# Causal masks in an attention block: from TensorE products to a VectorE add and GpSimd selects

## The edit

- The 256 + 256 mask products on PE, their bf16 tiles and the bf16 identity go.
- The maximum of a block that holds the diagonal is one DVE instruction, which adds a 512-wide fp32 mask to the scores in PSUM, writes them back and accumulates the maximum; other blocks keep the plain reduction.
- The main scores stay unmasked through the exponential. Pool sets the high and the low part of the probabilities to zero above the diagonal, with two selects of 128 x 128, after DVE has made the low part; the value products of those blocks wait for Pool.
- The ring of probability blocks grows from 4 to 5 and the value products run 3 slots behind instead of 2.
- Pool's other work is cut in pieces and placed at fixed slots between the masks. To make room in SBUF the raw weights are loaded into the place of their low part, and the turned half of the rotary embedding has one buffer of 512 columns instead of two.

```diff
+LOWEST = -3e38
...
-        self.ring = 4
-        self.lag = 2
+        self.ring = 5
+        self.lag = 3
...
-        ident16 = keep("ident16", [P, P], BF16)
-        mask_main = keep("mask_main", [P, P], BF16)
-        mask_max = keep("mask_max", [P, P], BF16)
...
+        rot = att("rot", [P, HALF], F32)
+        mask_max = att("mask_max", [P, HALF], F32)
...
-            diag = k1 == (qt + 1) * P
-            bank = max_bank(n)
-            mm = pe.matmul(bank[:, 0:k1 - k0], qst[0:96, j % 4, qt * P:(qt + 1) * P], kst[0:96, j % 4, k0:k1],
-                           start=True, stop=True)
-            if diag:
-                mm = pe.matmul(bank[:, k1 - k0 - P:k1 - k0], ident16[:], mask_max[:], start=False, stop=True,
-                               skip_group_check=True)
-            mm.then_inc(SA.max_ready, 1)
+            pe.matmul(max_bank(n)[:, 0:k1 - k0], qst[0:96, j % 4, qt * P:(qt + 1) * P], kst[0:96, j % 4, k0:k1],
+                      start=True, stop=True).then_inc(SA.max_ready, 1)
...
-            _, k0, k1, col = HA.max[i]
+            qt, k0, k1, col = HA.max[i]
             dve.wait_ge(SA.max_ready, HA.items * hb + n + 1)
-            dve.tensor_reduce(m_part[:, j % 2, col:col + 1], max_bank(n)[:, 0:k1 - k0], AX.X,
-                              ALU.max).then_inc(SA.max_used, 1)
+            scores, to = max_bank(n)[:, 0:k1 - k0], m_part[:, j % 2, col:col + 1]
+            if k1 == (qt + 1) * P:
+                dve.tensor_tensor_reduce(out=scores, in0=scores, in1=mask_max[:, HALF - (k1 - k0):HALF], scale=1.0,
+                                         scalar=LOWEST, op0=ALU.add, op1=ALU.max, accum_out=to).then_inc(SA.max_used, 1)
+            else:
+                dve.tensor_reduce(to, scores, AX.X, ALU.max).then_inc(SA.max_used, 1)
...
-            diag = q0 == kt * P
             bank = main_bank(u)
-            mm = pe.matmul(bank[:, 0:q1 - q0], kst[:, j % 4, kt * P:(kt + 1) * P], qst[:, j % 4, q0:q1],
-                           start=True, stop=True)
-            if diag:
-                mm = pe.matmul(bank[:, 0:P], ident16[:], mask_main[:], start=False, stop=True, skip_group_check=True)
-            mm.then_inc(SA.st_ready, 1)
+            pe.matmul(bank[:, 0:q1 - q0], kst[:, j % 4, kt * P:(kt + 1) * P], qst[:, j % 4, q0:q1],
+                      start=True, stop=True).then_inc(SA.st_ready, 1)
...
+        def masks_before(k):
+
+            return sum(HA.main[i % HA.n][0] * P == HA.main[i % HA.n][1] for i in range(k))
+
+        MASKS = masks_before(HA.slots)
+
+        def pool_mask(pool, g, k):
+
+            kt, q0, q1 = HA.main[k % HA.n]
+            u = HA.slots * g + k
+            if q0 != kt * P:
+                return
+            pool.wait_ge(SA.lo_done, u + 1)
+            for s in range(2):
+                diagonal = phl[s][:, u % HA.ring, 0:P]
+                last = pool.affine_select(out=diagonal, in_=raw(diagonal), compare_op=ALU.is_ge, fill=0.0,
+                                          base=0, pattern=[[1, P]], channel_multiplier=-1)
+            last.then_inc(SA.masked, 1)
...
-            pe.wait_ge(SA.lo_done, u + 1)
+            if q0 == kt * P:
+                pe.wait_ge(SA.masked, MASKS * g + masks_before(k + 1))
+            else:
+                pe.wait_ge(SA.lo_done, u + 1)
...
+        ROPE_POOL_AT = ((2, 4, 6), (9, 11, 13), (16, 18, 20), (23, 25, 27))
+        ADAPTER_ZERO, RESULT_ADD, RESULT = 6, 8, 14
+        WEIGHTS_POOL_AT = ((21, 22, 24), (33, 34, 35), (42, 43, 44))
+        WEIGHTS, STACKS = (15, 26, 36), (27, 29, 39, 1)
+        DENOMINATORS, STORE, ADAPTER_STORE = 4, 18, 41
...
-        def pool_a_rope(pool, g, i):
+        def pool_a_rope(pool, g, i, step):
             n, p, cols = rope_count(g, i), i // 2, slice(i % 2 * HALF, (i % 2 + 1) * HALF)
-            pool.wait_ge(turned, n)
-            pool.tensor_tensor(turn[:, cols], turn[:, cols], cos[:, cols], ALU.mult).then_inc(cos_done, 1)
-            pool.wait_ge(cos_done, n)
-            pool.wait_ge(sin_done, n)
-            pool.tensor_tensor(turn[:, cols], turn[:, cols], rot[:, cols], ALU.add).then_inc(rope_done, 1)
-            pool.wait_ge(SA.src_hi, n)
-            pool.tensor_tensor(src[p][1][:, cols], turn[:, cols], raw(src[p][0][:, cols]), ALU.subtract).then_inc(SA.src_lo, 1)
-
-        def sp_a_weights(sp, g, p, first=False):
-
-            n = 3 * g + p
-            if not first:
-                sp.wait_ge(SA.w_lo, n)
-            sp.dma_start(wq_raw[:], w_qkv[g, p]).then_inc(SA.w_in, 16)
+            if step == 0:
+                pool.wait_ge(turned, n)
+                pool.tensor_tensor(turn[:, cols], turn[:, cols], cos[:, cols], ALU.mult).then_inc(cos_done, 1)
+            elif step == 1:
+                pool.wait_ge(cos_done, n)
+                pool.wait_ge(sin_done, n)
+                pool.tensor_tensor(turn[:, cols], turn[:, cols], rot[:], ALU.add).then_inc(rope_done, 1)
+            else:
+                pool.wait_ge(SA.src_hi, n)
+                pool.tensor_tensor(src[p][1][:, cols], turn[:, cols], raw(src[p][0][:, cols]),
+                                   ALU.subtract).then_inc(SA.src_lo, 1)
...
+        def sp_a_weights(sp, g, p):
+
+            if g:
+                sp.wait_ge(SA.proj_done, proj_count(g - 1, (Q1, K1, V1)[p]))
+                if p:
+                    sp.wait_ge(akv_mm, 2 * (g - 1) + p)
+            sp.dma_start(wq_raw[p][:], w_qkv[g, p]).then_inc(SA.w_in[p], 16)
...
-            pool_a_rope(pool, g + 1, 0)
-            if not first:
-                a_result_add(pool, g - 1)
-            pool_a_rope(pool, g + 1, 1)
-            if not first:
-                a_result(pool, g - 1)
-            for i in (2, 3):
-                pool_a_rope(pool, g + 1, i)
-            for p in range(3):
-                if more >= 2:
-                    pool_a_weights(pool, g + 2, p)
+            for k in range(HA.slots):
+                pool_mask(pool, g, k)
+                for i, at in enumerate(ROPE_POOL_AT):
+                    if k in at:
+                        pool_a_rope(pool, g + 1, i, at.index(k))
+                if k == RESULT_ADD and not first:
+                    a_result_add(pool, g - 1)
+                if k == RESULT and not first:
+                    a_result(pool, g - 1)
+                for p, at in enumerate(WEIGHTS_POOL_AT):
+                    if k in at and more >= 2:
+                        pool_a_weights(pool, g + 2, p, (at.index(k),))
```

More of the change, by code:

```diff
@@ L200, in build_program @@
         y_out = att("y_out", [VROW, 2, HALF], F32)
-        rot = att("rot", [P, T], F32)
+        assert att.at <= over_w
+        att = Region(over_w)
         over_tables = att.at
-        assert over_tables == over_w
         cos = att("cos", [P, T], F32)
         sin = att("sin", [P, T], F32)
-        wq = [att.split(f"wq{p}", [P, CC, P]) for p in range(3)]
-        wq_raw = att("wq_raw", [P, CC, P], F32)
+        wq, wq_raw = [], []
+        for p in range(3):
+            wq.append(att.split(f"wq{p}", [P, CC, P]))
+            wq_raw.append(Region(att.at - CC * P * 4)(f"wq_raw{p}", [P, CC, P], F32))
+        rot = att("rot", [P, HALF], F32)
+        mask_max = att("mask_max", [P, HALF], F32)
         assert att.at == over_w + (2 * T + 7 * CC * P) * 4
@@ L313, in __init__ @@
                 self.y_rows = [sem(f"{n}y_rows{i}") for i in range(2)]
-                self.aux = sem(f"{n}aux")
-                self.w_in, self.w_hi, self.w_lo = sem(f"{n}w_in"), sem(f"{n}w_hi"), sem(f"{n}w_lo")
+                self.aux, self.masked = sem(f"{n}aux"), sem(f"{n}masked")
+                self.w_in = [sem(f"{n}w_in{i}") for i in range(3)]
+                self.w_hi, self.w_lo = sem(f"{n}w_hi"), sem(f"{n}w_lo")
                 self.proj_done, self.raw_in = sem(f"{n}proj_done"), sem(f"{n}raw_in")
                 self.src_hi, self.src_lo = sem(f"{n}src_hi"), sem(f"{n}src_lo")
-                self.v_hi, self.v_lo, self.fill = sem(f"{n}v_hi"), sem(f"{n}v_lo"), sem(f"{n}fill")
+                self.v_hi, self.v_lo = sem(f"{n}v_hi"), sem(f"{n}v_lo")
                 self.aug_in = [sem(f"{n}aug_in{i}") for i in range(2)]
@@ L470, in sp_start @@
             sp_load_x(sp, x_in.rearrange("(t p) c -> p t c", p=P))
-            sp_a_weights(sp, 0, 0, first=True)
+            sp_a_weights(sp, 0, 0)
             sp.dma_start(at_raw[:], adapter).then_inc(at_in, 16)
@@ L486, in pool_start @@
             pool.memset(ident[:], 0.0).then_inc(c_set, 1)
-            pool.memset(mask_main[:], 0.0).then_inc(c_set, 1)
             pool.memset(mask_max[:], 0.0).then_inc(c_set, 1)
             pool.memset(raw(ak_cur[:]), 0.0).then_inc(c_set, 1)
-            pool.wait_ge(c_set, 4)
+            pool.wait_ge(c_set, 3)
             row_minus_column = dict(base=0, pattern=[[-1, P]], channel_multiplier=1)
@@ L493, in pool_start @@
                                **row_minus_column).then_inc(c_set, 1)
-            pool.affine_select(out=mask_main[:], in_=mask_main[:], compare_op=ALU.is_ge, fill=MASKED,
```

(83 more changed lines are left out.)

## The program it belongs to

```python
q = _apply_rope(q, cos, sin)
k = _apply_rope(k, cos, sin)
scores = jnp.einsum('bhqd,bhkd->bhqk', q, k) / jnp.sqrt(jnp.asarray(hd, x.dtype))
causal = jnp.tril(jnp.ones((T, T), bool))
scores = jnp.where(causal, scores, jnp.asarray(-jnp.inf, x.dtype))
attn = jax.nn.softmax(scores, axis=-1)
y = jnp.einsum('bhqk,bhkd->bhqd', attn, v)
```

## The kernel as it stood

| before | |
|---|---|
| time, median of 3 runs (lowest to highest) | 1154.26 us (1153.21 to 1220.25) |
| the profiled execution: its time, and its span | 1152.12 us, 1150.3 us |
| busy PE, DVE, ACT, Pool | 1057.8, 750.8, 569.3, 308.2 us |
| mask products L587 and L653, 256 each: busy | 60.4 and 59.9 us |
| DVE maximum L613, 384 of them: busy, and idle before | 211.7 us, 163.6 us |
| Pool, rotary product, rotary sum, one result product: mean of one | 1776, 1286, 2395 ns |
| span of the 8 cores | 1142.2 to 1150.3 us |

### Profiler output for the unedited kernel

One profiled execution on the slowest core, in us unless ns is written; L12 is line 12 of the kernel. 1 busy time (PEld: TensorE's weight loads), 2 busy tenths in 40 slices (PEclk: granted clock), 3 DMA queues, 4 the chain that ended last, 5 costly groups with the idle time before them and its releaser, 6 DMA issues.

```text
span 1150.3 us, 15898 instructions; the slowest of 8 cores (1142.2 to 1150.3 us)
## 1 busy us (share of the span) xinstructions
PE 1057.8 (92%) x5560; PEld 798.7 (69%) x5560; DVE 750.8 (65%) x1570; ACT 569.3 (49%) x1175; POOL 308.2 (27%) x189
## 2 busy tenths in 40 slices
PE   2988999999999999999999977789998999998858
PEld 2766677767777777777777745558885888886747
DVE  7754767767767767767777669962575235726752
ACT  3503767666666666666676665681213010216710
POOL 2113343442433524425325102050042000013310
PEclk9989999999999999999999997899998999997979
DMA  7042143243152252333323252428202003115100
GB/s 221 19 101 71 29 107 77 70 109 85 55 134 63 70 122 58 101 94 80 102 68 79 66 118 56 150 83 293 74 1 73 1 1 128 74 49 129 39 1 37
DMA packets 39469, 94.49 MB, mean 82 GB/s; under 512 B 13502, under 2 KB 14558, under 8 KB 39390
## 3 DMA queue, kind: packets, MB, share of 16 engines
q1 hardware_dynamic: 39102, 92.43, 29.4%
q0 software_dynamic: 288, 1.05, 0.3%
HBM read 47.09 MB, written 10.44 MB: 50 GB/s over the span
## 4 chain that ended last, share of the span: by engine, by line
PE 73%; DVE 12%; DMA 5%; SPq 4%; issue 3%; ACT 3%; POOL 2%; ACTq 0%; DVEq 0%; POOLq 0%
PE banks L798 16%; PE banks L1817 14%; PE banks L699 8%; PE banks L584 5%; PE banks L650 5%; PE banks L450 2%; DVE m_part L613 2%; PE banks L2051 2%; PE banks L1807 2%; PE banks L2156 2%; PE banks L1237 2%; DVE prob_lo L678 2%; PE banks L825 2%; PE banks L2125 1%; SPq L636 1%
## 5 line engine op out<-in xcount | busy, mean ns | idle before, releaser
L613 DVE TENSOR_REDUCE m_part<-banks 128x1 f32<-128x512 f32 (+3 forms) x384 | 211.7, 553 | 163.6 <-PE banks L584 80.8
L662 ACT ACTIVATE banks<-banks 128x512 f32<-128x512 f32 (+3 forms) x384 | 184.4, 480 | 160.8 <-PE banks L653 82.4
L678 DVE TENSOR_TENSOR prob_lo<-banks,prob_hi 128x512 fp32r<-128x512 f32 (+3 forms) x384 | 209.6, 546 | 15.3 <-ACT prob_hi L671 14.4
L671 ACT CAST prob_hi<-banks 128x512 fp32r<-128x512 f32 (+3 forms) x384 | 185.1, 482 | 8.3
L584 PE MATMUL banks<-kst,qst 96*128 96x512 f32 (+3 forms) x384 | 154.7, 405 | 6.8 <-DVE m_row_lo L605 2.5
L650 PE MATMUL banks<-qst,kst 98*128 98x512 f32 (+3 forms) x384 | 138.4, 361 | 9.6 <-DVE prob_lo L678 7.4
L798 PE MATMUL banks<-xt_hi,wq_hi 128*128 128x512 f32 x336 | 139.5, 415 | 1.2 <-DVE vst L905 1.2
L699 PE MATMUL banks<-prob_hi,vst 128*66 128x512 f32 (+3 forms) x384 | 134.6, 351 | 5.5 <-ACT y_out L714 4.0
L798 PE MATMUL banks<-xt_hi,wq_lo 128*128 128x512 f32 x336 | 136.3, 406 | 0.0
L798 PE MATMUL banks<-xt_lo,wq_hi 128*128 128x512 f32 x336 | 135.9, 404 | 0.0
L699 PE MATMUL banks<-prob_lo,vst 128*66 128x512 f32 (+3 forms) x384 | 130.9, 341 | 0.0
(11 more groups left out here) (276 smaller groups left out, 1972.9 us busy)
## 6 DMA issues: line engine op xcount, KB each, us to landing
wq_raw<-w_qkv_dram SPq DMA_DIRECT2D x24, 512.0 KB, 4.0
X<-x_in_dram SPq DMA_DIRECT2D x8, 1024.0 KB, 10.2
qst<-srcq_hi SPq DMA_DIRECT2D x64, 128.0 KB, 2.4
kst<-srck_hi SPq DMA_DIRECT2D x64, 128.0 KB, 2.4
w_raw<-w_base_dram SPq DMA_DIRECT2D x12, 512.0 KB, 5.4
qst<-srcq_lo SPq DMA_DIRECT2D x32, 128.0 KB, 2.4
kst<-srck_lo SPq DMA_DIRECT2D x32, 128.0 KB, 2.5
y<-y_out SPq DMA_DIRECT2D x64, 64.0 KB, 2.0
```

Source lines behind the costliest of these rows:

```text
L613: dve.tensor_reduce(m_part[:, j % 2, col:col + 1], max_bank(n)[:, 0:k1 - k0], AX.X, ALU.max).then_inc(SA.max_used, 1)
L662: act.activation(scores, scores, ACT.Exp, scale=SCALE_A).then_inc(SA.exp_done, 1)
L671: act.copy(phl[0][:, u % HA.ring, 0:q1 - q0], main_bank(u)[:, 0:q1 - q0]).then_inc(SA.hi_done, 1)
L678: dve.tensor_tensor(phl[1][:, u % HA.ring, 0:q1 - q0], main_bank(u)[:, 0:q1 - q0], raw(phl[0][:, u % HA.ring, 0:q1 - q0]), ALU.subtract).t ...
```

## Timing with the edit

New time over old: 1.0275, so slower.

| | before | after |
|---|---|---|
| time, median | 1154.37 us (lowest 1153.21) | 1185.82 us (1182.4 to 1188.61, 4 runs) |
| ratio of after to before, 95% interval | | 1.0275 (1.024 to 1.0309) |
| span of the 8 cores | 1142.2 to 1150.3 us | 1175.1 to 1184.3 us |
| busy PE, DVE, ACT, Pool | 1057.8, 750.8, 569.3, 308.2 us | 1038.7, 763.4, 563.8, 437.8 us |
| start of the adapter keys' copy on ACT, first and last of seven | 148.5 and 643.3 us | 146.3 and 678.1 us |

What follows compares the result with a forecast made beforehand. The prediction took PE to set the pace in the first seven groups. From 1154.37 us before, 32 us of mask products gained less 18 to 20 us of stalls left 13 us: 1140 us, range 1125 to 1155.

Steps and rivals of the forecast that it cites:

- What PE is relieved of: Mask products leaving PE, 0.07 us each in the mean, 16 in each of 28 heads: 32 us gained.
- The last group gains nothing: The last group waits on DVE and the adapter, so it gains next to nothing.
- The stalls: PE idle because Pool's sums come late behind masks: some 3 us a group but the last, 18 to 20 in all.
- the four slots 8 to 11: Pool gets four masks, the sum, a rotary product and a rotary sum there: 7.8 us against 6.2 us of slots.
- Slot 11: ACT's rounding of rotated queries and keys waits for Pool's sum, holding up the exponentials: 2 to 3 us PE idle.
- Slot 25: The same wait of ACT's rounding for Pool's sum, holding up the exponentials: 1 us of PE idle.
- The clock: PE taken at full clock in the first seven groups; no term for losing it.
- The opposite side: Stalls and late masks reach 8 us a group, 56 against 32 gained: 1178 us; slower by over 2% had chance 0.07.
- late masks: Pool's masks arriving late for the value products; the third slot of lag was to cover most.
- DVE's maximum: DVE has room for the operand added to the maximum, being busy 110.5 of 150 us.

Runs made afterwards that it cites:

- either the sum: Kernel after the change, with only the rotary sum (slots 4, 11, 18, 25) moved ahead of the mask of its slot: 1180.6 us, 1.0228 of before.
- the weights' pieces: Kernel after the change, with Pool's three pieces of the q weights moved from slots 21, 22, 24 to 29, 31, 32: 1179.6 us, 1.0235 of before.

## Looking back

### Why the prediction was wrong

The prediction was 1140 us, in a range of 1125 to 1155; the kernel took 1185.8 us.

**The main cause.** Pool works in order, and the change put a wait for DVE in front of each mask. Behind these waits stand the rotary sum and the rotary low part of the next group, which ACT, PE and the stack loads need. With those pieces moved ahead of the mask of their slot, and nothing else changed, the kernel took 1137.2 us instead of 1185.8. With the low part alone moved it took 1159.9 us. With the same selects made on a spare tile without the wait it took 1122.9 us (median of three), and with the wait but with nobody waiting for the masks 1183.7 us, once.

**What PE is relieved of: right, a little small.** The prediction put 0.12 us on a mask product behind a wide block, 0.02 us behind a narrow one, 0.07 us in the mean and 32 us on all 448 of seven groups. With the rotary pieces ahead, where the clock is whole, PE is busy 458.2 us in six groups against 490.1 us before: 31.9 us for 384 mask products, 0.083 us each. The assumption that behind a narrow block the weight load would show anyway was wrong for the main blocks: the next product starts 0.06 us after a block of 128 columns, against 0.16 us with the mask product between them.

**The last group gains nothing: consistent.** From the last adapter keys' copy to the end both kernels need the same, 507.0 and 506.2 us.

**The stalls: right in kind, far too small; this step failed.** The prediction read that ACT's rounding would wait for a sum placed behind a mask, and took 2 to 3 us of PE idle in slot 11 and 1 us in slot 25, "some 3 us in each group". In six groups PE's idle time grew by 48.2 us, 8.0 us in each. It also took a slot as 1.55 us, where it was 1.72 us in the mean, so that the four slots 8 to 11, into which Pool's 7.8 us of work had to go, were 6.9 us and not 6.2. What was missed or mis-sized:

- Slot 11 was put at 2 to 3 us and cost 0.9 us, in five of the six groups. ACT waited up to 2.9 us for the sum there, and only the end of that reached PE, by way of DVE's low part. With the rotary pieces ahead of the masks this wait of PE was gone.
- Slot 25 was put at 1 us and cost 2.7 us on the average (18.6 us in 7 groups, 3.0 at most). Not the exponentials but the copy of the adapter keys, next in ACT's order, is what PE waits for there.
- The rotary low part of slot 27 was not looked at. It waits for DVE's block 27 (3.90 us in the trace), and the loads of the next group's first stack start after it. PE waited 12.6 us for them in 7 groups, and with this piece alone moved 25.9 us came back, the clock's share included.
- What DVE loses to Pool was not in the sum. The rotary product with the sine table took 1518 ns instead of 692, and 9.1 us of PE's new idle time in six groups stand within 1 us of the end of a lengthened one. That these waits come from it is read from the trace; no run took it away alone. Moving the rotary pieces did not: 10.4 us were left.
- The waits behind slot 4, 7.1 us in six groups, were not foreseen and stay with the rotary pieces ahead of the masks (7.0 us) and in the kernel whose masks don't wait (7.3 us). Their cause is open; the third slot of lag, which brings the stack load that ACT waits for later, was not run by itself.

**The clock: put at nothing; this term failed too.** The prediction started from full clock, as in the trace of before, and had no term for losing it. After an idle time of 2.98 us PE's products of 512 columns started 0.42 us apart, at 1.2 GHz, and the six groups ran at 0.96 in the mean. PE's busy time shows the price: 478.9 us after against 458.2 us for the same products with the pieces ahead, 20.7 us. There 28.1 us of idle time, in waits of 1.8 us and less, left the clock at 1.00 in the mean. The Trainium skill, "TensorE: Matmul & The Clock Gate", section "HAM oscillation — how this bites in real kernels", describes a kernel in which the wait between two bursts of products brings the clock down every time. The trace agrees for the waits of 2.98 and 2.19 us.

**The sum.** Over six groups: 31.9 us of products gained, 20.7 us lost to the clock, 48.2 us to idle time, together 37.0 us lost, which is the difference in length of the two stretches (531.8 less 494.8). With the pieces ahead of the masks the kernel stands at 31.9 us gained and 23.4 us of idle time more than before.

**The opposite side.** The prediction named 1178 us, with stalls of 8 us a group, as the strongest way to slower, and put 0.07 on slower by over 2%. The idle time was just that, 8.0 us, but not by late masks: no value product of PE waited for one in the trace after. That the number fits is in part luck; the clock made up the rest.

**DVE's maximum: right.** The add with the maximum takes 693 ns at 512 columns and a read of the accumulator 136 ns more, where the plain reduction took 690 ns. DVE still had idle time, and with the whole of it in place, but without the wait before each mask, the kernel reached 1122.9 us.

### What to carry to other kernels

- Before a wait is put into the queue of an engine that has time to spare, list what stands behind it in that queue and who needs it. Share of busy time says nothing here: Pool was busy 54% of the six groups (287.0 of 531.8 us) and cost 37 us. Put the pieces that others wait for ahead of those that wait.
- When TensorE is the engine at the limit and runs at full clock, ask what a stall does to the clock: here 48.2 us of new idle time, with waits of up to 3.0 us, cost another 20.7 us by the clock; in the kernel with the rotary pieces ahead of the masks 23.4 us of new idle time, in waits of 1.8 us and less, left the clock at 1.00.
- Work that is moved to Pool may also lengthen what DVE does. Look at the duration of DVE's instructions after the move, and not only at their number: here one took 2.80 instead of 0.69 us, and PE waited 1.53 us shortly after it.
- Shortening one of two waits in a row shows little (5 to 6 us for either the sum or the weights' pieces), the one behind it grows; look for the piece that ends the chain, here the low part before the load.

### What the runs showed of the hardware

The DVE product with the sine table (L962, two operands in SBUF) took 692 ns in the six groups before and 1518 ns in the mean after, up to 2827 ns. The timeline of the kernel after:

```profile
303.41 2.40 POOL L1098 TENSOR_TENSOR vt<-y,vt 128x1024 f32<-128x1024 f32 x1
...
304.50 1.85 DVE L962 TENSOR_TENSOR rot<-rot,sin 128x512 f32<-128x512 f32 x1
...
305.76 0.75 POOL L689 TENSOR_SCALAR_AFFINE_SELECT prob_hi<-prob_hi 128x128 fp32r<-128x128 f32 x1
```

Pool's product of 1024 columns (L1098) started first, at 303.41 us; DVE's started at 304.50 us and took 1.85 us, until 306.35 us, 0.54 us past the end of Pool's (305.81); and Pool's next select, which began at 305.76 us, took 0.75 instead of 0.29 us. Each looks as if it waited for the other to finish. The Trainium skill, "SBUF — State Buffer", section "SBUF: two separate sides", calls the port pair that DVE and GpSimd share an exclusive lock that whichever starts first holds for its whole instruction; it counts DVE instructions with two inputs in SBUF among those that take it. The trace agrees, also from the other side: before, where DVE began first, Pool's rotary product took 1776 ns in the mean, and 1414 ns after. In six groups this is 19.8 us of DVE time (24 x 826 ns). PE waited 9.1 us just behind such products; what of it reached the end was not measured by a run.
